# Sandwich layer on one core: the normalisation in front of the small product moved from VectorE to GpSimd

## The diff under test

The 8 `tensor_scalar` instructions of a batch that form (x1 - mean) x rs move from VectorE's round to GpSimd's program. VectorE tells GpSimd by a small memset that mean and rs are there. GpSimd now goes through all of `order`, so that it comes to (0,0), (0,1), (0,2), (1,0), (0,3), (1,1), (1,2), (2,0), (1,3), (2,1), (2,2), (2,3), each as (k, batch), and waits at each.

```diff
@@ dve_round
             for k, b in norms:
                 dve.wait_ge(sd_back, order.index((k, b)) + 1)
-                nc.vector.reciprocal(rs[:, of(b)], sd[:, of(b)]).then_inc(t_dve, 1)
+                last = nc.vector.reciprocal(rs[:, of(b)], sd[:, of(b)]).then_inc(t_dve, 1)
                 own += 1
                 dve.wait_ge(t_dve, own)
                 if k == 1:
-                    if b >= 2:
-                        dve.wait_ge(tr1_done, b - 1)
-                    for g in range(NT):
-                        last = nc.vector.tensor_scalar(in_tiles(xn1[b % 2])[:, g, :], x1[:, b * NT + g, :],
-                                                       mv[:, b * NT + g, 0:1], rs[:, b * NT + g:b * NT + g + 1],
-                                                       ALU.subtract, ALU.mult)
-                    last.then_inc(xn1_ready, 1)
+                    nc.vector.memset(gate[:, 0:1], 0.0).then_inc(rs1_ready, 1)
@@ pool_tail
             pool.wait_ge(x_back, 16)
-            for k, b in scaled_order:
-                if k == 0:
+            for k, b in order:
+                if k == 1:
+                    pool.wait_ge(rs1_ready, b + 1)
+                    if b >= 2:
+                        pool.wait_ge(tr1_done, b - 1)
+                    for g in range(NT):
+                        last = nc.gpsimd.tensor_scalar(in_tiles(xn1[b % 2])[:, g, :], x1[:, b * NT + g, :],
+                                                       mv[:, b * NT + g, 0:1], rs[:, b * NT + g:b * NT + g + 1],
+                                                       ALU.subtract, ALU.mult)
+                    last.then_inc(xn1_ready, 1)
+                elif k == 0:
                     pool.wait_ge(yn_ready, b + 1)
```

More of the change, by code:

```diff
@@ L398, in build @@
         x_back = sem("x_back")
-        t_dve = sem("t_dve")
+        t_dve, rs1_ready = sem("t_dve"), sem("rs1_ready")
         var_ready, sd_back, scale_ready = sem("var_ready"), sem("sd_back"), sem("scale_ready")
```

## The computation

```python
x = x + _layernorm(attention(_layernorm(x)))        # softmax(q k^T / 8 + bias) v, @ Wo + bo
x = x + _layernorm(ffn(_layernorm(x)))              # real(ifft(fft(x) @ w)) + bias

def _layernorm(x, axis=-1, eps=1e-05):
    m = jnp.mean(x, axis=axis, keepdims=True)
    v = jnp.var(x, axis=axis, keepdims=True)
    return (x - m) / jnp.sqrt(v + eps)
```

## Where the time went without the edit

| | before |
|---|---|
| time, median of 3 runs | 1439.61 us (1439.32 to 1441.24) |
| profiled execution, its own time | 1440.07 us |
| profiled execution, span | 1438.2 us |
| PE busy | 1333.3 us (93%) |
| DVE busy | 1161.0 us (81%) |
| ACT busy | 1168.9 us (81%) |
| POOL busy | 1119.5 us (78%) |
| L442 in all | 8.6 us, 32 instructions, mean 343 ns |

### Profiler output for the unedited kernel

The page is one execution under the profiler, slowest core; times in us unless marked ns, Lnnn a source line. Parts: engine busy times, 40 slices in busy tenths (PEclk is TensorE's granted clock), DMA queues, the critical chain, the costliest instruction groups (busy, mean ns, idle before and its releaser), DMA issues.

```text
span 1438.2 us, 42182 instructions
## 1 busy us (share of the span) xinstructions
PE 1333.3 (93%) x17558; PEld 887.4 (62%) x17558; DVE 1161.0 (81%) x3004; ACT 1168.9 (81%) x1375; POOL 1119.5 (78%) x569
## 2 busy tenths in 40 slices
PE   5269999999999999999999999999999999999834
PEld 2025666666666666666666666666666666666634
DVE  6378888888888888888888888888888888888375
ACT  3049888888888888888988888888898888889644
POOL 6029888888888888888888888888888888889823
PEclk9989999999999999999999999999999999999977
DMA  5433222223333322222333333222223333320202
GB/s 156 113 84 86 77 69 70 61 69 86 86 85 86 86 78 71 78 67 51 86 86 86 86 86 86 71 74 67 55 78 86 85 85 86 85 74 14 60 1 59
DMA packets 66079, 109.79 MB, mean 76 GB/s; under 512 B 10880, under 2 KB 28928, under 8 KB 65728
## 3 DMA queue, kind: packets, MB, share of 16 engines
q1 hardware_dynamic: 65888, 107.10, 28.0%
HBM read 53.35 MB, written 3.24 MB: 39 GB/s over the span
## 4 chain that ended last, share of the span: by engine, by line
PE 86%; POOL 4%; issue 3%; DVE 2%; ACT 2%; SPq 0%; POOLq 0%; DMA 0%; DVEq 0%; ACTq 0%
PE st L570 29%; PE pre L557 15%; PE pv L587 9%; PE pv L585 8%; PE pv L586 8%; PE aux L605 6%; PE aux L633 4%; PE aux L616 3%; POOL PP L676 3%; PE aux L626 2%; POOL ys L480 0%; PE aux L594 0%; ACT ys L460 0%; ACT P L641 0%; POOL PP L476 0%
## 5 line engine op out<-in xcount | busy, mean ns | idle before, releaser
L676 POOL TENSOR_TENSOR PP<-P,PP 128x1024 f16<-128x1024 f32 x512 | 1078.1, 2135 | 236.8 <-ACT PP L649 236.6
L687 DVE CUSTOM_DVE_ANT_0 pre<-pre,toep 128x1024 f32<-128x1024 f32 x512 | 629.7, 1230 | 87.5 <-issue 87.3
L641 ACT ACTIVATE P<-st 128x1024 f32<-128x1024 f32 x512 | 515.1, 1021 | 56.8 <-DVE st L698 55.2
L649 ACT ACTIVATE PP<-P 128x1024 f16<-128x1024 f32 x512 | 526.6, 1056 | 4.2
L570 PE MATMUL st<-q,k 128*128 128x512 f16 x2048 | 509.8, 379 | 2.0 <-ACT P L641 2.0
L585 PE MATMUL pv<-V,PP 128*128 128x65 f16 x4096 | 414.5, 193 | 4.2 <-POOL PP L676 2.6
L586 PE MATMUL pv<-V,PP 128*128 128x64 f16 x4096 | 414.7, 193 | 0.0
L587 PE MATMUL pv<-V,PP 128*128 128x65 f16 x4096 | 413.8, 195 | 0.1
L585 PEld LDWEIGHTS pv<-V,PP 128*128 128x128 f16 x4096 | 381.3, 99 | 42.4 <-POOL PP L676 3.2
L586 PEld LDWEIGHTS pv<-V,PP 128*128 128x128 f16 x4096 | 380.2, 97 | 34.0
L587 PEld LDWEIGHTS pv<-V,PP 128*128 128x128 f16 x4096 | 380.6, 97 | 0.0
(11 more groups left out here) (98 smaller groups left out, 971.3 us busy)
## 6 DMA issues: line engine op xcount, KB each, us to landing
toep<-brow_d SPq DMA_DIRECT2D x64, 480.0 KB, 4.5
q<-hiT SPq DMA_DIRECT2D x128, 128.0 KB, 2.4
k<-hiT SPq DMA_DIRECT2D x128, 128.0 KB, 2.4
near<-erow_d SPq DMA_DIRECT2D x64, 154.0 KB, 3.4
q<-loT SPq DMA_DIRECT2D x64, 128.0 KB, 2.4
k<-loT SPq DMA_DIRECT2D x64, 128.0 KB, 2.4
k<-far_d SPq DMA_DIRECT2D x64, 64.0 KB, 2.0
PP<-L_attn_x SPq DMA_DIRECT2D x4, 512.0 KB, 7.3
```

Of the source, the lines that this page charges most:

```text
L641: nc.scalar.activation(P32[:, a % RING, :], st[a % 2][:, :], ACT.Exp).then_inc(exp_done, 1)
L649: nc.scalar.activation(PP[:, u % 2, j, 0, :], P32[:, a % RING, :], ACT.Copy).then_inc(ph_done, 1)
L676: nc.gpsimd.tensor_tensor(PP[:, u % 2, j, 1, :], P32[:, a % RING, :], PP[:, u % 2, j, 0, :], ALU.subtract).then_inc(lo_done, 1)
L687: nc.vector.tensor_tensor_reduce(out=pre[:, :], in0=pre[:, :], in1=toep[:, u % 4, 128 * tile:128 * tile + N], scale=1.0, scalar=-3.0e38, o ...
```

## A guess before measuring

TensorE was taken to bound the main loop, the change to act only in the last 50 us; the last product starting near 1428.5 instead of 1421.68 gave +7 us, so 1446.8 us, range 1443.5 to 1451.5.

## Measured

The edit cost 1.4% of the run time.

The change makes the kernel slower. After: 1460.68 us median (1459.05 to 1461.18, 4 runs); before, beside it: 1439.65 us (1439.32 to 1441.24). The ratio is 1.0139, with a 95% interval of 1.0124 to 1.0154. The predicted 1446.8 us and its range up to 1451.5 us were too low.

A forecast was written before the change was run, and what follows sets the result against it.

The forecast's parts named there:

- That the freed VectorE would not pay for it: Last 50 us: VectorE gives up four bursts of 2.14 us, but early in the chain; the replacements are slower and later.
- That batches 0 and 1 pay for the place: Last stage: normalised batch 0 near 1399 instead of 1392.2 us, behind batch 2's addition; batch 1's copy 11 us late.
- The price of a burst: GpSimd normalising one batch: 8 x 0.40 to 0.45 = 3.2 to 3.6 us, estimated from a 398 ns copy.
- Slack in ScalarE and TensorE gives back some 4 us: Behind batch 1's copy: batches 2 and 3 have no addition in front; last product starts near 1428.5 instead of 1421.68.
- Everything behind the start of the last product stays as long: End of the kernel: no step behind the last product's start gets longer, so the sum is +7 us.
- VectorE held up by GpSimd's bursts: Last stage: if VectorE must wait for whole bursts of normalisation, 2 to 4 us come on top.
- The strongest way to the other side: GpSimd takes about 0.2 us a tile, early batches arrive 3 us sooner, about 1442 us; within 0.2% given 0.07.

## Afterwards

### Why the prediction was right in direction and wrong in size

The main cause of the measured outcome is the place of the normalisation in GpSimd's program: 13.0 of the 18.8 us that the last stage grew. With the normalisation still on GpSimd, but batches 0 and 1 in front of the additions of batches 2 and 3, the stage took 69.65 us instead of 82.64 us and the kernel 1445.34 us instead of 1460.68 us. The other 5.8 us are the price in the better place: 6.22 us a batch against 2.14 us on VectorE. With the multiplication left out in both, the same swap took 13.7 us off the stage (78.16 to 64.43 us). The step of the prediction that failed is another one: the price that it put on a burst, 3.2 to 3.6 us where 6.22 us were measured.

- **That the freed VectorE would not pay for it: right.** 8.6 us of VectorE's work went away, and the kernel became 21 us slower by the medians.
- **That batches 0 and 1 pay for the place: right.** Forecast was a normalisation that waits for ScalarE's scaling and an addition, and then a second round in series, because ScalarE's next square roots stand behind the copy of transposes. Signalled at 1391.95 us, batch 0 began at 1397.27; signalled at 1407.35, batch 1 began at 1412.74. ScalarE stood idle 10.68 us in front of each of the two copies. With these two batches back on VectorE only 3.1 us of the 18.8 remained.
- **The price of a burst: the term that failed.** It was taken from a copy of the same shape, 398 ns, as 3.2 to 3.6 us a batch. The instruction reads two values per partition and does two operations; it took 792 ns, a burst 6.22 us. A copy is no measure for it: with the multiplication left out an instruction still took 605 ns. Against the forecast's 3.4 us that is 2.8 us a batch, 11 us for four batches in series, most of the 13.9 us by which the time was missed. The forecast's own steps show it. Put back by the 1.77 us by which the stage began later, the normalised batch 0 came at 1401.7 us (forecast 1399), batch 1's copy at 1419.2 us (forecast 1413), and the last product began at 1439.3 us (forecast 1428.5), 10.8 us late.
- **"Slack in ScalarE and TensorE gives back some 4 us" behind batch 1's copy: wrong, by the same term.** Batch 1's copy came 17.4 us late in the stage and the last one 17.6 us. A burst of 6.2 us filled the slack in front of the two late batches, so the chain runs through them too. With bursts of 4.66 us (the multiplication left out) the last copy came 16.3 us behind batch 1's, not 18.9 us as after the change or 18.7 us as before, so 2.4 us were given back against the kernel before. Where batches 0 and 1 were undisturbed, the late two cost 3.1 us.
- **"Everything behind the start of the last product stays as long": wrong by 1.7 us.** TensorE waited 2.88 us for the last normalisation, did the transposes at the low level (1.2 GHz, granted clock 0.5, 1.97 us instead of some 1.1) and began the last product there: 5.51 us instead of 3.84. With one operation a batch it took 6.77 us, nearly all at the low level, and so took back 1.26 us of what the shorter bursts had saved; with the order put right it took 3.85 us.
- **VectorE held up by GpSimd's bursts, 2 to 4 us feared: it did not happen.** The fear came from a product on 128x8 in the kernel before: it began at 1381.78 us, took 2.14 us and ended at 1383.92 us, as a GpSimd addition did (1381.56 to 1383.90 us). After the change the same product right behind the start of batch 2's burst, at 1422.64 us, took 0.17 us, and a sum on 128x8 in the middle of the burst 0.32 us. A burst is eight instructions of 0.8 us, and not even one of them held the product up. The Trainium skill, "GPSIMD Engine Reference", section 1 "Specifications", says that GpSimd shares its SBUF interfaces with VectorE and contends with VectorE instructions that have two SBUF inputs. The trace agrees for the product of 2.14 us, which is such an instruction, but not for the same one of 0.17 us beside the burst; why is open.
- **The strongest way to the other side, GpSimd at 0.2 us a tile and 1442 us: refuted** by the same 792 ns.
- **Not in the forecast:** the profiled run after entered the stage 1.77 us later. The three profiles with a granted clock of 0.68 to 0.70 from 20 to 40 us entered it at 1375.04 to 1376.16 us, the three with 1.00 at 1373.37 to 1374.45 us, and both kinds of profile ran the same code up to there. Why the clock fell in the former is open; no run varied it.

The measured parts add up: 13.0 us of place (1.7 of them through the clock of the last product) and 5.8 us of price make the 18.8 us of the stage, and 1.8 us came ahead of it, together the 20.6 us by which the span grew. The miss adds up too: 10.8 us up to the start of the last product, 1.7 us in it and 1.8 us ahead of the stage, 14.3 us against the 13.9 us of the medians.

### What to carry to other kernels

Before work moves to another engine, write down that engine's program and ask what stands in front of the moved piece and what the piece's consumer holds up; here a free engine began 5.3 us late twice because of the line above it, and moving two entries of its program up by one place each brought back 13.0 us. Take the price from an instruction with the same operation and operands, or leave the range wide: a copy of the same shape was wrong by a factor of two. Relief of the busiest engine need not pay in a stage of short steps through all engines. VectorE was the busiest here (46.75 of the stage's 63.81 us before); with the order put right and a burst of 4.66 us (the multiplication left out) its relief only balanced the longer burst, 1440.25 us against 1440.63.

### What the runs showed of the hardware that was not expected

- GpSimd's `tensor_scalar` on 128x128 f32 took 792 ns with two operations and 605 ns with one, VectorE's 343 ns, GpSimd's copy of that shape 398 ns. Whether the values per partition make up the rest between 398 and 605 ns was not tried. The Trainium skill, "GPSIMD Engine Reference", section 4.1 "Engine selection", calls GpSimd about 2 times slower for two-input work and roughly at line rate with one input. This instruction has one tensor input and was 2.3 times slower than on VectorE by the means of one (792 / 343), or 2.9 times by the burst of eight (6.22 / 2.14 us), so the trace does not bear out the second half at this size.
- Less waiting ahead of TensorE did not mean a higher clock for it. With bursts of 6.22 us TensorE idled 2.88 us, did the last transposes at the low level (1.97 us), and the last product took 5.51 us (mean granted clock 0.68 from 1440 to 1447 us). With bursts of 4.66 us it idled 1.76 us and did the transposes in 1.09 us, and yet the product took 6.77 us (granted clock 0.55). This is one profile of each; what set the moment of the fall is open.
